# Feature-transformer kernel: four accumulating gathers made plain, slot adds and late weight parts reordered

## The chip, the cores and the metric

One Trainium2 chip, all 8 cores. The batch of 2048 is cut into 256 rows a core, and every core runs the same program with no exchange. The time is device microseconds of the slowest core.

## What is computed

`transform(idx)` sums, for each of 2048 rows, the feature rows of 30 indices (a repeated index counts once) and clips the sum; four dense layers follow.

```python
def transform(idx):                       # idx: 2048 x 30, values below 4476
    feats = _one_hot_features(idx)        # 2048 x 4476, ones where an index occurs
    return jnp.clip(feats @ ft_w.T, -1.0, 1.0)   # ft_w: 512 x 4476
w = transform(white_indices)
b = transform(black_indices)
h = jnp.concatenate([w, b], axis=1)       # 2048 x 1024
h = jax.nn.relu(h @ w1.T + b1)            # 512
h = jax.nn.relu(h @ w2.T + b2)            # 256
h = jax.nn.relu(h @ w3.T + b3)            # 128
out = (h @ wo.T + bo).squeeze(-1)         # 2048
```

## The kernel before

A core has two sides (white, black) of 256 rows, so four blocks of 128 rows. Three blocks go by matmul, the fourth (`GATHERED_BLOCK`) by indirect DMA.

**The three blocks by matmul.** VectorE compares codes with indices (line 357) into one-hot tables, 24 groups in all; TensorE multiplies them (`count`, line 503) to counts; ScalarE turns each group's counts into 0 or 1 in `multihot` (line 450, `place_multihot`). `onehots_ready` counts VectorE's compared groups, `multihot_ready` ScalarE's copies. Then TensorE multiplies `multihot` with the feature weights. These come in 43 tiles of 128 rows (35 of `ft_w`, 8 of `w1`) in 22 pairs, by 22 DMAs (chunks) of SyncE's queue, 512 KB each but the last. To keep fp32 accuracy each pair is split: the high part (rounded to fp32r, line 460 on ScalarE, or line 366 on VectorE for the pairs in `HIGH_AFTER`) and the low part (the rest, line 249, VectorE, `make_low`). TensorE multiplies with both (line 508): first the high parts of tiles 0 to 11 among the counts, then their low parts, then tiles 12 to 29 with high and low part of each for all three blocks, then the last five tiles block by block (blocks 0, 2, 1). The high and low parts lie in rings of 12 tiles (`RING`): a high part waits on `tile_used`. The staging ring has 16 tiles: chunk c waits for low part c - 8.

**The gathered block.** GpSimd issues 30 indirect DMAs (line 287), each of one feature row of 512 fp32 for each of 128 rows, into 10 slots of `sums`: two kept (0, 1) and eight others (2 to 9). An accumulating gather (`again`) adds into the slot and waits for what is in it; a plain one overwrites it. `GATHER_PLAN` before: gathers 0 to 9 plain, 10 to 17 accumulating, 18 to 29 plain. Two neighbouring slots are one fill: VectorE adds them to the kept two (`add_slots`, line 386), and only then are they gathered into again. Before there are 10 fills. Gathers 2 to 9 wait also for a count of groups (`GATHERED_BEHIND`, line 302).

**Order on VectorE.** A list written out by hand: low parts 0 to `EARLY_PAIRS` - 1 (21 of them), with eight adds in front of those that `ADDED_BEFORE` names; then clips of blocks 0 and 2 (line 406), the last two adds, the low parts of the transposed blocks (line 399), the low part of the last pair, the clip of block 1, the sum of the two kept slots (line 420) and its clip. Every engine works in order, so what stands behind a wait waits too.

**The end.** TensorE transposes each clipped block (`turn`, line 585, in the order block 0, 2, 1, gathered), ScalarE and VectorE split it into parts (lines 478 and 399), and layer 1 follows (line 609), then layers 2 (lines 648 and 639), 3 (658) and the output (664). The high copies of the pairs from `EARLY_PAIRS` on run on ScalarE behind the second transposed block.

Of the kernel before, what the change touches and what calls it, by code (L numbers as in the profile page):

```python
# [14 lines left out]
HIGHS = -(-FEATURES // TILE)  # L15
# [10 lines left out]
KEPT = 2  # L26
SLOTS = 8


GATHER_PLAN = [(slot, False) for slot in range(KEPT + SLOTS)]  # L30
GATHER_PLAN += [(KEPT + slot, True) for slot in range(SLOTS)]
GATHER_PLAN += [(KEPT + number % SLOTS, False) for number in range(ACTIVE - len(GATHER_PLAN))]
assert len(GATHER_PLAN) == ACTIVE

# [38 lines left out]
RING = 12  # L73
PAIR = 2
PAIRS = -(-TILES // PAIR)
FIRST_PAIRS = RING // PAIR
LAST_TILES = 5

EARLY_PAIRS = (HIGHS - LAST_TILES + RING) // PAIR

HIGH_BEFORE = {4: 0, 6: 1, 9: 2, 13: 3, 20: 5}

HIGH_AFTER = {18: 4}

ADDED_BEFORE = {8: 1, 10: 1, 12: 1, 14: 1, 16: 1, 17: 1, 19: 1, 20: 1}

FIRST_ORDER, SECOND_ORDER, THIRD_ORDER = [*range(8)], [8, 9], [10, 11]

# [5 lines left out]

MARKED_FIRST = 12

GATHERED_BEHIND = {2: 4, 3: 8, 4: 10, 5: 14, 6: 16, 7: 18, 8: 22, 9: 24}

MARKED_AFTER = 14

# [3 lines left out]
def nnue_kernel(nc, indices, code_table, gather_indices, unit_matrix, weight_tiles, feature_rows, w2, w3,  # L106
# [4 lines left out]
    with ExitStack() as ctx:  # L111
# [85 lines left out]
        onehots_ready = sem("onehots_ready")  # L197
# [85 lines left out]
        def _(pool):  # L283
# [15 lines left out]
            pool.wait_ge(row_steps, 4)  # L299
            for number in range(1, ACTIVE):  # L300
                if number in GATHERED_BEHIND:
                    pool.wait_ge(onehots_ready, GATHERED_BEHIND[number])
                slot, again = GATHER_PLAN[number]
                if number == MARKED_FIRST:
                    pool.wait_ge(row_steps, 8)
                before = sum(slot == other for other, _ in GATHER_PLAN[:number])
                if again:
                    pool.wait_ge(gathered[slot], 16 * before)
                elif before:

                    filled = [fill for fill, (first, _, at) in enumerate(FILLS)
                              if first - (first - KEPT) % 2 == slot - (slot - KEPT) % 2 and at < number - number % 2]
                    pool.wait_ge(slots_added, filled[-1] + 1)
                gather(number, rows_wanted)

        @block.vector
        def _(dve):
# [78 lines left out]
            def make_hidden0_low(i):  # L396
                to = positions_of(TURN_ORDER[i])
                dve.wait_ge(hidden0_high_made, i + 1)
                nc.vector.tensor_tensor(hidden0_low[to], turned[i % 2].rearrange("p (m n) -> p m n", n=TILE),
                                        hidden0_high[to].bitcast(F32), ALU.subtract).then_inc(hidden0_low_made, 1)  # L400

            def clip(i):
                dve.wait_ge(transform_done, i + 1)
                if i >= 2:
                    dve.wait_ge(block_turned, i - 1)
                nc.vector.tensor_scalar(clipped[i % 2][:, :], transform[:, TURN_ORDER[i], :], 1.0, -1.0,  # L406
                                        ALU.min, ALU.max).then_inc(transform_clipped, 1)


            clip(0)  # L410
            clip(1)
            for fill in range(added, len(FILLS)):
                add_slots(fill)
            make_hidden0_low(0)
            make_hidden0_low(1)
            for pair in range(EARLY_PAIRS, PAIRS):
                make_low(pair)
            clip(2)
            dve.wait_ge(slots_added, len(FILLS))
            nc.vector.tensor_tensor(sums[:, 0, :], sums[:, 0, :], sums[:, 1, :], ALU.add).then_inc(slots_added, 1)  # L420
            dve.wait_ge(slots_added, len(FILLS) + 1)
            nc.vector.tensor_scalar(sums[:, 0, :], sums[:, 0, :], 1.0, -1.0, ALU.min, ALU.max).then_inc(sums_clipped, 1)
            make_hidden0_low(2)
            make_hidden0_low(3)

            dve.wait_ge(last_weights_loaded, 32)
            nc.vector.tensor_copy(w2_high, w2_sb[:, :, :]).then_inc(w2_parts_made, 1)
# [291 lines left out]
```

## Time and profile before

| | us |
|---|---|
| runs, median of 3 | 102.83 (102.32 to 103.03) |
| the profiled execution | 101.41 |
| its span, slowest core (core 4) | 99.7 |
| spans of the 8 cores | 94.7 to 99.7 |
| TensorE busy | 90.0 (90%) |
| VectorE busy | 67.0 (67%) |
| ScalarE busy | 42.7 (43%) |
| GpSimd busy | 48.0 (48%) |
| moved by DMA | 20.28 MB, 203 GB/s over the span |

The profile is of one execution. Engines are named PE (TensorE), PEld (its weight loads), DVE (VectorE), ACT (ScalarE), POOL (GpSimd), SP (SyncE). Times in its views are us from the span's start. "[x <-E Ly]" behind an instruction says that its engine stood idle x us before it, and what ended that. q0 is GpSimd's DMA queue, q1 that of SyncE. A timeline row with "x6" merges six instructions in a row.

### The profile page before, as it was taken

How to read it: one execution, taken by the hardware profiler on the slowest of the kernel's cores; microseconds unless marked ns; L12 is line 12 of the kernel's file. 1: busy time of each engine (PE TensorE's matmuls, PEld its weight loads, DVE VectorE, ACT ScalarE, POOL GpSimd, SP SyncE). 2: the span in 40 equal slices, each digit the busy share in tenths (PEclk: the TensorE clock that was granted, in tenths of full speed). 3: DMA queues.
4: the chain of work that ended last, by engine and by line, in shares of the span. 5: the costliest groups of instructions: out<-in, count | busy, mean ns of one | idle time of the engine just before them, and what ended most of it. 6: DMA issues, size and time to landing. Idle time of an engine off the chain costs nothing.

```text
span 99.7 us, 1312 instructions; the slowest of 8 cores (94.7 to 99.7 us)
## 1 busy us (share of the span) xinstructions
PE 90.0 (90%) x475; PEld 70.7 (71%) x475; DVE 67.0 (67%) x91; ACT 42.7 (43%) x61; POOL 48.0 (48%) x37
## 2 busy tenths in 40 slices
PE   4998959999989999999999999997509999999982
PEld 1355737667568888888888888884308899999970
DVE  0599999986996063493908576959999861563720
ACT  3126998875960178833334444440002402204342
POOL 7734997884688888787430708265600000000000
PEclk9999995799999999999999999999965599999999
DMA  1899999998678999999999999995437000000000
GB/s 45 149 306 286 309 322 327 310 341 268 155 270 222 279 270 289 295 300 286 288 303 296 349 275 317 293 326 173 118 94 245 25 0 0 0 0 0 0 0 7
DMA packets 7216, 20.28 MB, mean 203 GB/s; under 512 B 1336, under 2 KB 1833, under 8 KB 7209
## 3 DMA queue, kind: packets, MB, share of 16 engines
q1 hardware_dynamic: 4162, 12.18, 38.7%
q0 software_dynamic: 2912, 7.87, 30.2%
q10 hardware_dynamic: 135, 0.13, 0.4%
q8 instruction: 4, 0.07, 0.2%
q14 instruction: 3, 0.02, 0.1%
HBM read 20.18 MB, written 0.00 MB: 202 GB/s over the span
## 4 chain that ended last, share of the span: by engine, by line
DMA 34%; PE 22%; DVE 18%; issue 11%; POOL 10%; ACT 1%; ACTq 0%; DVEq 0%; POOLq 0%
DMA sums<-feature_rows_dram,rows_wanted 34%; PE banks L609 11%; POOL sums L287 8%; DVE high_hot L357 5%; DVE low_hot L357 4%; PE banks L508 4%; DVE sums L386 4%; DVE low_part L249 3%; PE banks L585 3%; PE banks L648 2%; POOL later L295 1%; PE banks L639 1%; PE banks L658 1%; POOL later L293 1%; DVE clipped L406 1%
## 5 line engine op out<-in xcount | busy, mean ns | idle before, releaser
L287 POOL DMA_INDIRECT sums<-feature_rows_dram,rows_wanted x29 | 44.3, 1526 | 22.2 <-DVE sums L386 11.3
L508 PE MATMUL banks<-high_part,multihot 128*128 128x512 f32 x105 | 36.0, 429 | 1.0 <-ACT multihot L450 1.0
L460 ACT ACTIVATE high_part<-stage 128x1024 fp32r<-128x1024 f32 (+1 forms) x21 | 21.9, 1042 | 21.9 <-PE banks L508 21.9
L508 PE MATMUL banks<-low_part,multihot 128*128 128x512 f32 x105 | 30.4, 399 | 0.6 <-DVE low_part L249 0.6
L249 DVE TENSOR_TENSOR low_part<-stage,high_part 128x1024 fp32r<-128x1024 f32 (+1 forms) x22 | 25.5, 1194 | 4.3 <-ACT high_part L460 4.1
L508 PEld LDWEIGHTS banks<-high_part,multihot 128*128 128x128 f32 x105 | 20.9, 201 | 5.9 <-ACT multihot L450 1.7
L508 PEld LDWEIGHTS banks<-low_part,multihot 128*128 128x128 f32 x105 | 20.3, 194 | 5.2 <-DVE low_part L249 1.0
L386 DVE TENSOR_TENSOR sums<-sums 128x1024 f32<-128x1024 f32 x10 | 12.2, 1223 | 11.4 <-DMA sums<-feature_rows_dram,rows_wanted 11.4
L450 ACT ACTIVATE multihot<-banks 128x560 fp32r<-128x560 f32 x24 | 14.5, 645 | 7.5 <-PE banks L503 7.0
L503 PE MATMUL banks<-high_hot,low_hot 120*128 120x140 f16 x96 | 16.4, 306 | 0.9 <-issue 0.3
L503 PEld LDWEIGHTS banks<-high_hot,low_hot 120*128 120x128 f16 x96 | 9.3, 121 | 6.5 <-issue 3.8
L357 DVE TENSOR_TENSOR high_hot<-codes,high 120x1120 f16<-120x1120 f16 (+1 forms) x13 | 9.0, 690 | 1.3 <-PE banks L503 0.9
L478 ACT ACTIVATE hidden_high<-banks 128x512 fp32r<-128x512 f32 x4 | 2.4, 599 | 16.5 <-PE banks L585 16.5
L526 PE MATMUL banks<-zeros 128*128 128x512 f16 x21 | 7.9, 485 | 1.4 <-POOL zeros L292 1.4
L609 PE MATMUL banks<-hidden_high,high_part 128*128 128x256 f32 x32 | 8.6, 287 | 0.0
L609 PE MATMUL banks<-hidden_high,low_part 128*128 128x256 f32 x32 | 8.4, 280 | 0.0
L357 DVE TENSOR_TENSOR low_hot<-codes,low 120x1024 f16<-120x1024 f16 (+1 forms) x13 | 8.3, 638 | 0.0
L609 PE MATMUL banks<-hidden_low,high_part 128*128 128x256 f32 x32 | 7.1, 281 | 0.0
L489 ACT ACTIVATE stage<-banks,bias 128x256 f32<-128x256 f32 (+1 forms) x8 | 3.2, 419 | 7.8 <-PE banks L609 5.1
L609 PEld LDWEIGHTS banks<-hidden_high,low_part 128*128 128x128 f32 x32 | 6.0, 189 | 0.0
L609 PEld LDWEIGHTS banks<-hidden_high,high_part 128*128 128x128 f32 x32 | 6.0, 188 | 0.0
L585 PE MATMUL banks<-identity,clipped 128*128 128x128 f32 x12 | 2.8, 375 | 3.5 <-DVE clipped L406 3.5
(41 smaller groups left out, 44.4 us busy)
## 6 DMA issues: line engine op xcount, KB each, us to landing
stage<-weight_tiles_dram SPq DMA_DIRECT2D x21, 512.0 KB, 9.7
w_sb<-w_dram SPq DMA_DIRECT2D x1, 512.0 KB, 3.9
sums<-feature_rows_dram,rows_wanted POOLq DMA_INDIRECT x29, 10.6
stage<-weight_tiles_dram SPq DMA_DIRECT2D x1, 256.0 KB
codes<-codes_dram ACTq DMA_DIRECT2D x1, 131.2 KB, 2.4
w_sb<-w_dram SPq DMA_DIRECT2D x1, 128.0 KB, 3.9
codes<-codes_dram SPq DMA_DIRECT2D x1, 120.0 KB
identity<-identity_dram SPq DMA_DIRECT2D x1, 64.0 KB
```

The source lines that it names most:

```text
L249: return engine.tensor_tensor(low_part[:, in_ring(pair, RING), :], stage[:, in_ring(pair, STAGE_RING), :], high_part[:, in_ring(pair, RING ...
L287: nc.gpsimd.indirect_dma_start(out=sums[:, slot, :], out_offset=None, in_=feature_rows, in_offset=bass.IndirectOffsetOnAxis(ap=rows[:, num ...
L357: last = nc.vector.tensor_tensor(hot[:, slots, :, :], table.unsqueeze(1).to_broadcast(shape), wanted[:, quads].rearrange("p (g q) -> p g q ...
L386: nc.vector.tensor_tensor(sums[:, 0:KEPT, :], sums[:, 0:KEPT, :], sums[:, slot:slot + 2, :], ALU.add).then_inc(slots_added, 1)
L450: nc.scalar.activation(multihot[:, :, g * GROUP_COLUMNS:(g + 1) * GROUP_COLUMNS].rearrange("p h (q b) -> p h q b", b=QUAD), count_ring[:, ...
L460: nc.scalar.activation(high_part[:, in_ring(pair, RING), :], stage[:, in_ring(pair, STAGE_RING), :], ACT.Copy).then_inc(high_made, 1)
L489: nc.scalar.activation(to, source, ACT.Relu, bias=bias[:, column:column + 1]).then_inc(layer_read, 1)
L503: last = nc.tensor.matmul(count_ring[:, g % COUNT_RING, q, 0:COUNTS], low_hot[:, g % HOT_RING, :, q], high_hot[:, g % HOT_RING, :, q], sta ...
L508: return nc.tensor.matmul(transform[:, b, :], multihot[:, tile, b * TILE:(b + 1) * TILE], part[:, tile % RING, :], start=tile == FIRST_ORD ...
L526: nc.tensor.matmul(transform[:, 0, :], zeros[:, 0:TILE], zeros[:, :], start=True, stop=True)
L585: last = nc.tensor.transpose(turned[i % 2][:, m * TILE:(m + 1) * TILE], source[:, m * TILE:(m + 1) * TILE], identity[:, :])
L609: last = nc.tensor.matmul(layer1[:, t, 0:ROWS], part[:, tile % RING, t * TILE:(t + 1) * TILE], hidden[:, side, m, :], stop=final, start=si ...
```

## The change

- The accumulating gathers are those into slots 6 to 9 alone (numbers 10 to 13); 14 to 29 are plain. The fills become 12, so two adds more.
- `ADDED_BEFORE` names low parts 0, 1, 6, 8, 10, 12, 13, 15, 16, 18: ten adds stand ahead of the clips, two behind the third clip.
- `EARLY_PAIRS` is 19: the low parts of pairs 19 and 20 move behind the clips (and behind the sum of the kept slots), their high copies on ScalarE behind the second transposed block. The clip of block 1 now comes ahead of the last two adds.
- The high copy of pair 1 moves from ScalarE (ahead of group 6) to VectorE (behind group 10).
- Gathers 2 to 9 wait for `multihot_ready` (ScalarE's copies) at other counts.

```diff
--- before.py
+++ after.py
@@ -28,7 +28,7 @@
 
 
 GATHER_PLAN = [(slot, False) for slot in range(KEPT + SLOTS)]
-GATHER_PLAN += [(KEPT + slot, True) for slot in range(SLOTS)]
+GATHER_PLAN += [(KEPT + slot, True) for slot in range(SLOTS // 2, SLOTS)]
 GATHER_PLAN += [(KEPT + number % SLOTS, False) for number in range(ACTIVE - len(GATHER_PLAN))]
 assert len(GATHER_PLAN) == ACTIVE
 
@@ -76,15 +76,15 @@
 FIRST_PAIRS = RING // PAIR
 LAST_TILES = 5
 
-EARLY_PAIRS = (HIGHS - LAST_TILES + RING) // PAIR
-
-
-
-HIGH_BEFORE = {4: 0, 6: 1, 9: 2, 13: 3, 20: 5}
-
-HIGH_AFTER = {18: 4}
-
-ADDED_BEFORE = {8: 1, 10: 1, 12: 1, 14: 1, 16: 1, 17: 1, 19: 1, 20: 1}
+EARLY_PAIRS = (HIGHS - LAST_TILES + RING) // PAIR - 2
+
+
+
+HIGH_BEFORE = {4: 0, 9: 2, 13: 3, 20: 5}
+
+HIGH_AFTER = {10: 1, 18: 4}
+
+ADDED_BEFORE = {0: 1, 1: 1, 6: 1, 8: 1, 10: 1, 12: 1, 13: 1, 15: 1, 16: 1, 18: 1}
 
 FIRST_ORDER, SECOND_ORDER, THIRD_ORDER = [*range(8)], [8, 9], [10, 11]
 
@@ -96,7 +96,7 @@
 
 MARKED_FIRST = 12
 
-GATHERED_BEHIND = {2: 4, 3: 8, 4: 10, 5: 14, 6: 16, 7: 18, 8: 22, 9: 24}
+GATHERED_BEHIND = {2: 2, 3: 5, 4: 7, 5: 10, 6: 12, 7: 15, 8: 18, 9: 21}
 
 MARKED_AFTER = 14
 
@@ -299,7 +299,7 @@
             pool.wait_ge(row_steps, 4)
             for number in range(1, ACTIVE):
                 if number in GATHERED_BEHIND:
-                    pool.wait_ge(onehots_ready, GATHERED_BEHIND[number])
+                    pool.wait_ge(multihot_ready, GATHERED_BEHIND[number])
                 slot, again = GATHER_PLAN[number]
                 if number == MARKED_FIRST:
                     pool.wait_ge(row_steps, 8)
@@ -409,19 +409,21 @@
 
             clip(0)
             clip(1)
+            make_hidden0_low(0)
+            make_hidden0_low(1)
+            clip(2)
             for fill in range(added, len(FILLS)):
                 add_slots(fill)
-            make_hidden0_low(0)
-            make_hidden0_low(1)
-            for pair in range(EARLY_PAIRS, PAIRS):
-                make_low(pair)
-            clip(2)
             dve.wait_ge(slots_added, len(FILLS))
             nc.vector.tensor_tensor(sums[:, 0, :], sums[:, 0, :], sums[:, 1, :], ALU.add).then_inc(slots_added, 1)
             dve.wait_ge(slots_added, len(FILLS) + 1)
             nc.vector.tensor_scalar(sums[:, 0, :], sums[:, 0, :], 1.0, -1.0, ALU.min, ALU.max).then_inc(sums_clipped, 1)
+            make_low(EARLY_PAIRS)
+            make_low(EARLY_PAIRS + 1)
             make_hidden0_low(2)
             make_hidden0_low(3)
+            for pair in range(EARLY_PAIRS + 2, PAIRS):
+                make_low(pair)
 
             dve.wait_ge(last_weights_loaded, 32)
             nc.vector.tensor_copy(w2_high, w2_sb[:, :, :]).then_inc(w2_parts_made, 1)
```

## Rows read from the trace of the kernel before

**Rows 1.** Page, 40 slices of 2.49 us (clock, DMA) and its chain by engine

```profile
PEclk9999995799999999999999999999965599999999
DMA  1899999998678999999999999995437000000000
...
DMA 34%; PE 22%; DVE 18%; issue 11%; POOL 10%; ACT 1%; ACTq 0%; DVEq 0%; POOLq 0%
```

**Rows 2.** Cores view: span and mean granted TensorE clock

```profile
core 3: 95.9 us, clock 0.982
core 4: 99.7 us, clock 0.949
...
core 7: 99.3 us, clock 0.981
```

**Rows 3.** Waits view, core 4: who waited for whom, total, times, longest

```profile
DVE sums L386 <- DMA sums<-feature_rows_dram,rows_wanted: 11.4, 6, 3.1
...
PE banks L585 <- DVE clipped L406: 3.5, 1, 3.5
```

**Rows 4.** Timeline of PE, core 4: start, us, engine, line, op, [idle before <-releaser]

```profile
14.32 0.49 PE L508 MATMUL banks<-high_part,multihot 128*128 128x512 f32 x1 [1.04 <-ACT multihot L450]
...
41.81 0.84 PE L508 MATMUL banks<-low_part,multihot 128*128 128x512 f32 x3
...
68.42 0.50 PE L508 MATMUL banks<-low_part,multihot 128*128 128x512 f32 x1 [0.61 <-DVE low_part L249]
...
74.70 1.11 PE L585 MATMUL banks<-identity,clipped 128*128 128x128 f32 x4 [3.49 <-DVE clipped L406]
...
80.40 0.28 PE L609 MATMUL banks<-hidden_high,high_part 128*128 128x256 f32 x1
```

**Rows 5.** Timeline of PE, core 3, around the first turns

```profile
73.22 0.66 PE L585 MATMUL banks<-identity,clipped 128*128 128x128 f32 x4 [3.45 <-DVE clipped L406]
...
76.47 0.28 PE L609 MATMUL banks<-hidden_high,high_part 128*128 128x256 f32 x1
```

**Rows 6.** Timeline of DVE, core 4

```profile
18.89 0.69 DVE L366 CAST high_part<-stage 128x1024 fp32r<-128x1024 f32 x1
...
24.67 6.89 DVE L249 TENSOR_TENSOR low_part<-stage,high_part 128x1024 fp32r<-128x1024 f32 x6
35.69 2.58 DVE L249 TENSOR_TENSOR low_part<-stage,high_part 128x1024 fp32r<-128x1024 f32 x2 [4.12 <-ACT high_part L460]
41.36 1.23 DVE L386 TENSOR_TENSOR sums<-sums 128x1024 f32<-128x1024 f32 x1 [3.10 <-DMA sums<-feature_rows_dram,rows_wanted]
...
57.85 1.23 DVE L386 TENSOR_TENSOR sums<-sums 128x1024 f32<-128x1024 f32 x1 [1.72 <-DMA sums<-feature_rows_dram,rows_wanted]
...
66.00 1.23 DVE L386 TENSOR_TENSOR sums<-sums 128x1024 f32<-128x1024 f32 x1 [1.42 <-DMA sums<-feature_rows_dram,rows_wanted]
...
73.96 1.28 DVE L406 TENSOR_SCALAR clipped<-banks 128x512 f32<-128x512 f32 x2
```

**Rows 7.** Timeline of POOL, core 4: gathers 2, 9, 10, 11 and 28

```profile
8.89 6.95 POOL L287 DMA_INDIRECT sums<-feature_rows_dram,rows_wanted  x1 [2.59 <-DVE low_hot L357]
...
25.52 1.18 POOL L287 DMA_INDIRECT sums<-feature_rows_dram,rows_wanted  x1 [1.33 <-issue]
27.01 2.60 POOL L287 DMA_INDIRECT sums<-feature_rows_dram,rows_wanted  x1 [0.30 <-issue]
29.91 1.93 POOL L287 DMA_INDIRECT sums<-feature_rows_dram,rows_wanted  x1 [0.31 <-issue]
...
68.00 1.18 POOL L287 DMA_INDIRECT sums<-feature_rows_dram,rows_wanted  x1 [1.35 <-DVE sums L386]
```

**Rows 8.** Timeline of ACT, core 4: high copy of pair 1, last four multihot copies

```profile
12.14 1.07 ACT L460 ACTIVATE high_part<-stage 128x1024 fp32r<-128x1024 f32 x1
...
26.89 2.23 ACT L450 ACTIVATE multihot<-banks 128x560 fp32r<-128x560 f32 x4
```

**Rows 9.** Chain of work in order of time, 83 to 85 us, core 4

```profile
83.84 1.42 PE banks L609 x12
```

## Prediction

> **What bounds the kernel now.** I read the page first, then the cores, the waits, and the timelines of the engines that wait. The page's slices [rows 1] show DMA at nine tenths from about 2 to 67 us, TensorE's clock below full twice, and a chain of work in which gathers' DMA holds 34% and PE 22%: the gather stream (30 indirect DMAs by GpSimd, q0) and the weight stream (q1) share a full DMA. The cores [rows 2] end between 95.9 and 99.7 us of those listed; core 4 is the slowest, and all else here is core 4 unless named. In its waits [rows 3] VectorE stands 11.4 us for gathers in front of slot adds, and TensorE 3.5 us for a clip. The second comes of the first: VectorE works in order, so a low part (or a clip) behind an add waits for that add's gathers.
>
> TensorE's timeline [rows 4] gives the price in three places: 1.04 us at 14.32 (for ScalarE's multihot copy of group 7), 0.61 us at 68.42 (for a low part), 3.49 us at 74.70 (for clip 0, which VectorE reached at 73.96 [rows 6] behind eight adds and 21 low parts). After the last of these TensorE is at half clock: from turn 0 to the first product of layer 1 it takes 80.40 - 74.70 = 5.70 us, while core 3, which also waited 3.45 us but kept its clock, takes 76.47 - 73.22 = 3.25 us [rows 5]. So on core 4 the late clip costs 3.49 + 2.45 = 5.9 us.
>
> **The change, part by part.** The sum is made against the profiled execution: span 99.7 us on core 4, run 101.41 us. The median of the three runs, 102.83 us, is 1.4% above that run; I carry a difference in us over to it.
>
> *Early front.* The high copy of pair 1 leaves ScalarE (1.07 us at 12.14 [rows 8], ahead of the copies of groups 6 and 7) for VectorE, where such a copy takes 0.69 us [rows 6]. TensorE's wait for group 7's copy, 1.04 us [rows 4], is as long as what leaves, so I take it as gone: -1.0. VectorE's later compares slip by 0.6 us; where TensorE has no slack to them (groups 14 and 15, behind the second marking) up to 0.6 of the 1.0 comes back. Range of this term -1.0 to -0.4; on core 4, slow at that point anyway, -1.0.
>
> *When gather 10 can go.* It is the first accumulating gather in both kernels. It must follow gather 9 on GpSimd, and gather 9 now waits for 21 ScalarE copies in place of 24 compared groups. Copy 21 is the first of the four that start at 26.89 and last 2.23 us [rows 8], so it ends at 27.5, or 26.5 with the front's 1.0 us. GpSimd starts 0.77 us after its releaser (add ended 67.23 [rows 6], gather 28 at 68.00 [rows 7]), takes 1.18 us for a gather like number 9 and 0.30 us to the next [rows 7]. Gather 10 thus starts at 26.5 + 0.8 + 1.2 + 0.3 = 28.7 us; before it was 27.01: 1.7 us later.
>
> *What now stands behind it.* Before, the add that needs gathers 10 and 11 is add 0, in front of low part 8; it started at 41.36, 14.35 us after gather 10 started, and low parts 6 and 7 had gone ahead of it at 35.69 [rows 6]. Now fills 0 and 1 are plain, their adds sit before low parts 0 and 1, and the add that needs gathers 10 and 11 is number 2, **before low part 6**. With the same 14.35 us it starts at 43.1. An add and a low part take about 1.15 us each in a row (6.89 us for six [rows 6]), so low part 6 is ready at 45.4. TensorE wants it at 41.81 [rows 4], or 40.8 with the front's gain. That is a new wait of 4.6 us: **+4.6**. Behind it in VectorE's queue are low part 7 and all others; GpSimd waits for add 2 with gather 18, the weight queue for low part 6 with chunk 14. The disputed price is the 14.35 us. From below: GpSimd's own work on gathers 10 and 11 is 2.60 + 0.31 + 1.93 = 4.84 us [rows 7], which would give no wait at all. From above: 14.35 + 3.2 (third rival). I take the measured value, because DMA is as full then as before: six weight chunks are released by low parts 0 to 5 in both.
>
> *Two adds earlier, two low parts later.* Before the clips VectorE has 8 adds + 21 low parts = 29 now, and 10 + 19 = 29 after: nothing is saved in number. What changes is the end: after low part 6 at 45.4 come 12 low parts and 7 adds, 19 x 1.15 = 22 us, so VectorE can be done at 67.3. TensorE, from low part 6 to the last of block 0, needs 68.42 - 0.61 - 41.81 = 26.0 us [rows 4], so 71.4. Four us of slack, if the gathers keep up: two accumulating pairs go by each 5.5 us ((57.85 - 41.36) / 3), plain ones each 4.1 us ((66.00 - 57.85) / 2) [rows 6], and of the ten pairs behind the first fills only two still accumulate. So the waits for the low part and the clip go: **-0.6 - 3.5 = -4.1**, and with them the slow clock there: **-2.4**. If that slack is gone, up to 3.5 comes back (fourth rival).
>
> *Clock after the new wait.* TensorE's clock fell after 3.49 us idle on core 4 and stayed full after 3.45 us on core 3. After 4.6 us I expect it to fall. The earlier dip, after the 1.04 us wait, is 5 and 7 tenths in two slices of 2.49 us [rows 1], 0.8 x 2.49 = 2.0 us of lost work; the late one, 6, 5 and 5 tenths, 3.5 us. Bounds 0 and +3.5; I take the single dip, **+2.0**, since the matmuls around low part 6 are dense and the chip had recovered from the first dip among such matmuls.
>
> *The tail.* Low parts of pairs 19 and 20 and their high copies now run behind the clips. VectorE does clip 2, two adds, the sum and its clip (0.6 + 2.3 + 0.7 + 0.4 = 4.0 us, estimated from the adds' 1.15 us and half-size forms), then low part 19, ready about 5.2 us after block 1 is done. TensorE has 24 + 12 products of layer 1 at 1.42 us a dozen and two turns, 4.3 + 0.9 = 5.2 us [rows 9], before it needs it: **+0.2**, range 0 to +1. ScalarE's two more copies lie beside the first 24 products. Twelve slot adds in place of ten change nothing else; the last gather is number 29 as before.
>
> *The weights.* Chunk 14 and those behind wait for low part 6 and later, so they start some 8 us later than before. ScalarE makes high part 14 long before TensorE's turn for it (five pairs, 13.6 us at 2.72 us a pair), which covers it; if not, it shows as waits for a high part. The Trainium skill, DMA: Bandwidth & Descriptors, section Queues, rings and completion order, says that each DMA engine goes round its queues packet by packet. No row here shows packets, and the sum is the same with or without it.
>
> Sum: 99.7 - 1.0 + 4.6 - 4.1 - 2.4 + 2.0 + 0.2 = 99.0 us, 0.7 below before. On the runs' median: 102.83 - 0.7 = **102.1 us**. By its own terms this case spans 100.3 to 103.9 (front +0.6, clock -2.0 to +1.5, tail +0.8, cores that differ).
>
> **The rivals.**
>
> *Gathers 10 and 11 land early enough.* Adds 0 and 1 hold low parts 0 and 1 back, so weight chunks come to the DMA a little later, and the 14.35 us shrink to about 10. Then low part 6 is in time, the new wait and its dip go, and core 4 would end at 99.7 - 1.0 - 4.1 - 2.4 + 0.2 = 92.4. Another core would then be last (core 7 is at 99.3 [rows 2]), and one dip of 2.0 us is likely somewhere: about 94.4, so 97.5 on the median. For it: gather 10's GpSimd time is 2.60 us of 14.35. Against: four to six chunks are queued in either kernel.
>
> *GpSimd is held by VectorE.* Adds 0 and 1 and low parts 0 to 5 form one unbroken run of 6.89 + 2.3 = 9.2 us, until about 33.5. Gather 2 took 6.95 us beside VectorE's unbroken compares where others take 0.95 to 1.18 [rows 7]. If gather 10 is held likewise it ends at 34.5 in place of 28.7 + 2.6 = 31.3: 3.2 us more wait at low part 6. That gives 99.0 + 3.2 = 102.2, so **105.3 us, slower**. It decides against the forecast's sign once the wait at low part 6 is longer than about 5.3 us. Against: before, gather 10 took only 2.60 us within the run that began at 24.67 [rows 6, 7]. The Trainium skill, SBUF — State Buffer, section Who interferes with whom, says that a VectorE instruction with two SBUF inputs contends with a GpSimd one that reads SBUF and that the first to start holds the pair. By that rule gather 10 would be held as told; the trace agrees for gather 2 only, if that is its cause.
>
> *The clips stay late, as 29 operations stand ahead of them as before.* The change then doesn't do what it says: plain gathers are no sooner there, because late weights share the DMA. Half of the 3.5 us and the dip come back on top: 99.0 + 1.8 + 1.2 = 102.0, so about 105.1.
>
> **How the numbers follow.** Forecast 0.52, gathers early 0.25, GpSimd held 0.15, clips late 0.08. Within 1% (about 1.0 us, what a measurement here can tell from no change) is 101.8 to 103.9. Of the forecast's 0.52, 0.22 lie below, 0.21 within, 0.09 above. Faster 0.22 + 0.25 = 0.47, rounded 0.46; same 0.21; slower 0.09 + 0.15 + 0.08 = 0.32, rounded 0.33. The range 97.3 to 105.4 leaves out half of the early case and half of the two slow ones.
>
> **What would show it.** Right: gather 10 starts near 28.7; VectorE stands idle some 9 us before its third add; TensorE waits 3 to 5 us for the low part at its first tile behind the ring (tile 12), with low clock after it; no wait for a clip. Wrong: VectorE's third add starts before 40, or TensorE still waits for clip 0, or gather 10's row is far above 2.6 us. The forecast is wrong as a whole if no engine waits near 41 us.

## The result, and the profile after

The changed kernel takes **103.67 us** (median of 5 runs, 103.00 to 103.99); the kernel before, run beside it, 102.32 us (5 runs, 101.77 to 103.03). In some executions the cores of one half of the chip run at a lower clock: medians and ranges here are over all runs, ratios with an interval over the undisturbed ones. The ratio is 1.030, 95% interval 1.016 to 1.044: slower, where I had forecast 102.1 us and thought faster likelier. How much slower is less sure. The two medians above stand 1.3% apart, and a later batch gave 1.013 (1.008 to 1.019), so 1.3% is the safer figure. The profiled execution of after took 103.0 us, its span 101.3 us. In its code, lines behind 433 stand two further down (the product is L510, the turn L587, ScalarE's copies L452 and L462).

The cores of after, span and clock, to be read against [rows 2]:

```profile
core 4: 97.9 us, clock 0.983
core 5: 100.1 us, clock 0.983
core 6: 100.1 us, clock 0.966
core 7: 101.3 us, clock 0.966
```

Core 4, the slowest before, gained 1.8 us. Core 7 lost 2.0 us and is last now. Core 4 first, TensorE's timeline around tile 12 and at the first turn:

```profile
39.64 0.84 PE L510 MATMUL banks<-high_part,multihot 128*128 128x512 f32 x3
44.92 1.65 PE L510 MATMUL banks<-low_part,multihot 128*128 128x512 f32 x3 [4.44 <-DVE low_part L249]
...
74.74 0.60 PE L587 MATMUL banks<-identity,clipped 128*128 128x128 f32 x4
```

and the same of core 7:

```profile
42.47 0.84 PE L510 MATMUL banks<-high_part,multihot 128*128 128x512 f32 x3
46.80 0.98 PE L510 MATMUL banks<-low_part,multihot 128*128 128x512 f32 x3 [3.49 <-DVE low_part L249]
...
74.08 0.50 PE L510 MATMUL banks<-low_part,multihot 128*128 128x512 f32 x1 [0.40 <-DVE low_part L249]
...
78.09 0.66 PE L587 MATMUL banks<-identity,clipped 128*128 128x128 f32 x4
```

The forecast's shape is there: a new wait for a low part at tile 12, and no wait at the clip, where [rows 4] and [rows 5] had 3.5 us. The wait stands on all eight cores, 3.3 to 5.3 us. VectorE's and GpSimd's timelines on core 4 show its cause:

```profile
27.75 5.76 DVE L249 TENSOR_TENSOR low_part<-stage,high_part 128x1024 fp32r<-128x1024 f32 x5
42.51 1.22 DVE L386 TENSOR_TENSOR sums<-sums 128x1024 f32<-128x1024 f32 x1 [9.00 <-DMA sums<-feature_rows_dram,rows_wanted]
43.65 2.35 DVE L249 TENSOR_TENSOR low_part<-stage,high_part 128x1024 fp32r<-128x1024 f32 x2
```

```profile
26.85 1.79 POOL L287 DMA_INDIRECT sums<-feature_rows_dram,rows_wanted  x1 [2.58 <-ACT multihot L452]
28.95 2.62 POOL L287 DMA_INDIRECT sums<-feature_rows_dram,rows_wanted  x1 [0.30 <-issue]
```

Gather 10 starts at 28.95 (forecast 28.7), its add at 42.51 (forecast 43.1), low part 6 behind it. On cores 5 and 7 GpSimd looks otherwise (first fence core 7, gathers 9, 10 and 13; second fence VectorE of core 7):

```profile
28.58 5.26 POOL L287 DMA_INDIRECT sums<-feature_rows_dram,rows_wanted  x1 [4.42 <-ACT multihot L452]
34.11 1.59 POOL L287 DMA_INDIRECT sums<-feature_rows_dram,rows_wanted  x1 [0.27 <-issue]
...
41.96 1.54 POOL L287 DMA_INDIRECT sums<-feature_rows_dram,rows_wanted  x1 [2.62 <-DMA sums<-feature_rows_dram,rows_wanted]
```

```profile
27.26 5.76 DVE L249 TENSOR_TENSOR low_part<-stage,high_part 128x1024 fp32r<-128x1024 f32 x5
44.39 1.22 DVE L386 TENSOR_TENSOR sums<-sums 128x1024 f32<-128x1024 f32 x1 [11.37 <-DMA sums<-feature_rows_dram,rows_wanted]
```

Two things happen to gather 9 there. It starts late, at 28.6 against 26.9 on core 4, since it waits for ScalarE's copy 21. ScalarE's timeline of core 7 shows that copy (first of the last four) behind a high copy and a copy that itself waited for TensorE's counts:

```profile
25.70 0.64 ACT L452 ACTIVATE multihot<-banks 128x560 fp32r<-128x560 f32 x1 [1.65 <-PE banks L505]
26.23 1.05 ACT L462 ACTIVATE high_part<-stage 128x1024 fp32r<-128x1024 f32 x1
27.18 2.21 ACT L452 ACTIVATE multihot<-banks 128x560 fp32r<-128x560 f32 x4
```

And it lasts 5.26 us, where a plain gather took 1.18 us [rows 7]. It ends at 33.84, 0.82 us after VectorE's run of low parts ends (27.26 + 5.76 = 33.02); on core 5 it is 28.49 + 5.36 = 33.85, against the same 33.02. So gather 10 starts at 34.1, five us later than on core 4. It is fast then (1.59 us), its add starts 1.9 us later than core 4's, and three gathers further on GpSimd waits 2.62 us for data.

**The books, core by core.** The end is cut at two points of TensorE's timeline: where it wants the low part of tile 12 (start of that row less its wait), and turn 0. All in us, after less before:

| term | forecast (core 4) | core 4 | core 7 | mean of 8 |
|---|---|---|---|---|
| tile 12's low part wanted | -1.0 | -1.3 | +1.3 | -0.5 |
| new wait there | +4.6 | +4.4 | +3.5 | +4.3 |
| other waits up to turn 0 | -4.1 | -4.1 | -4.0 | -3.0 |
| the rest up to turn 0 (clock) | +2.0 | +1.0 | +2.1 | +1.6 |
| turn 0 to the end | -2.2 | -1.8 | -0.9 | -0.9 |
| sum | -0.7 | -1.8 | +2.0 | +1.5 |

On core 4 the six numbers agree with the forecast within 1.1 us. The mean over the cores has another sign, for two reasons: the cost (new wait and clock, 5.9) is near the 6.6 that was forecast and falls on every core, and the saving that was read from core 4 (6.3) is 3.9 on average.

Each column compares one execution with one other, and the first line differs between executions by more than the change moves it: cores reach tile 12 at 40.4 to 43.4 us in before, 39.9 to 43.5 in after and 39.9 to 44.5 in after's repeat (experiment 7). On core 7 of after, TensorE waited 1.4 and 0.6 us for ScalarE's copies at 26.5 and 28.0 us, and its granted clock was 0.60 from 28 to 32 us, where core 4 had 1.00. Why the front runs late on some cores is open. The mean is firmer: in the later batch the mean span of the eight cores was 97.7 us before and 99.0 changed, the slowest core's 99.9 and 101.4 (over the runs that its ratio uses).

### The profile page after: what moved, and what is told of

The parts are those of the page before. It is cut to its first block, busy times and chain, and to the rows that moved or that the text cites. A ratio compares the mean times of both kernels' runs of the same rounds, so it can differ in the third digit from the quotient of the medians.

```text
span 101.3 us, 1316 instructions; the slowest of 8 cores (97.4 to 101.3 us)
## 1 busy us (share of the span) xinstructions
PE 90.8 (90%) x475; PEld 71.0 (70%) x475; DVE 69.6 (69%) x94; ACT 41.7 (41%) x60; POOL 51.3 (51%) x37
## 3 DMA queue, kind: packets, MB, share of 16 engines
q1 hardware_dynamic: 4162, 12.18, 40.4%
## 4 chain that ended last, share of the span: by engine, by line
DVE 27%; DMA 23%; PE 22%; issue 14%; POOL 8%; ACT 3%; DVEq 0%; ACTq 0%; POOLq 0%
DMA sums<-feature_rows_dram,rows_wanted 23%; DVE low_part L249 8%; PE banks L611 7%; DVE high_hot L357 5%; POOL sums L287 5%; PE banks L505 5%; DVE low_hot L357 5%; PE banks L510 4%; DVE sums L386 4%; PE banks L650 2%; ACT multihot L452 1%; POOL later L295 1%; PE banks L587 1%; DVE repeated L327 1%; DVE marks L321 1%
## 5 line engine op out<-in xcount | busy, mean ns | idle before, releaser
L287 POOL DMA_INDIRECT sums<-feature_rows_dram,rows_wanted x29 | 47.5, 1638 | 21.2 <-ACT multihot L452 7.9
L510 PE MATMUL banks<-high_part,multihot 128*128 128x512 f32 x105 | 35.7, 430 | 0.1
L510 PE MATMUL banks<-low_part,multihot 128*128 128x512 f32 x105 | 30.7, 404 | 3.9 <-DVE low_part L249 3.9
L462 ACT ACTIVATE high_part<-stage 128x1024 fp32r<-128x1024 f32 (+1 forms) x20 | 20.5, 1035 | 25.1 <-PE banks L510 23.4
L386 DVE TENSOR_TENSOR sums<-sums 128x1024 f32<-128x1024 f32 x12 | 14.7, 1221 | 20.2 <-DMA sums<-feature_rows_dram,rows_wanted 18.5
L510 PEld LDWEIGHTS banks<-low_part,multihot 128*128 128x128 f32 x105 | 20.4, 195 | 9.3 <-DVE low_part L249 5.1
L510 PEld LDWEIGHTS banks<-high_part,multihot 128*128 128x128 f32 x105 | 21.3, 204 | 4.7 <-ACT multihot L452 0.4
L452 ACT ACTIVATE multihot<-banks 128x560 fp32r<-128x560 f32 x24 | 14.5, 640 | 8.6 <-PE banks L505 7.5
L528 PE MATMUL banks<-zeros 128*128 128x512 f16 x21 | 8.9, 543 | 1.4 <-POOL zeros L292 1.4
L528 PEld LDWEIGHTS banks<-zeros 128*128 128x128 f16 x21 | 2.7, 133 | 4.5 <-issue 3.0
```

The source lines that it names most:

```text
L287: nc.gpsimd.indirect_dma_start(out=sums[:, slot, :], out_offset=None, in_=feature_rows, in_offset=bass.IndirectOffsetOnAxis(ap=rows[:, num ...
L386: nc.vector.tensor_tensor(sums[:, 0:KEPT, :], sums[:, 0:KEPT, :], sums[:, slot:slot + 2, :], ALU.add).then_inc(slots_added, 1)
L452: nc.scalar.activation(multihot[:, :, g * GROUP_COLUMNS:(g + 1) * GROUP_COLUMNS].rearrange("p h (q b) -> p h q b", b=QUAD), count_ring[:, ...
L462: nc.scalar.activation(high_part[:, in_ring(pair, RING), :], stage[:, in_ring(pair, STAGE_RING), :], ACT.Copy).then_inc(high_made, 1)
L510: return nc.tensor.matmul(transform[:, b, :], multihot[:, tile, b * TILE:(b + 1) * TILE], part[:, tile % RING, :], start=tile == FIRST_ORD ...
L528: nc.tensor.matmul(transform[:, 0, :], zeros[:, 0:TILE], zeros[:, :], start=True, stop=True)
```

## The experiments

"Theory" below: the add that needs gathers 10 and 11 stands ahead of low part 6, and all that makes gather 10 late (ScalarE's gate, GpSimd held beside VectorE's run) shows as TensorE's wait. Rival: the slower end comes from another part of the change (the front, the late parts, the plain gathers).

**1. The adds later.** After, with the adds of fills 2 and 3 two low parts and one low part later.

```diff
-ADDED_BEFORE = {0: 1, 1: 1, 6: 1, 8: 1, 10: 1, ...}
+ADDED_BEFORE = {0: 1, 1: 1, 8: 1, 9: 1, 10: 1, ...}
```

> The changed kernel with adds 2 and 3 moved from before low parts 6 and 8 to before low parts 8 and 9; gates and all else as changed. If the wait of VectorE for gathers 10 and 11 in front of low part 6 is what the change costs, TensorE's wait at tile 12 (3.3 to 5.3 us on the eight cores) and the clock dip after it go, and the slowest core ends 4 to 6 us sooner than with the change, 96 to 97 us. If GpSimd's late gather 9 is what costs, cores 5 and 7 stay last, and no more than 1 to 2 us is won.

101.83 us (100.22 to 102.66, 5 runs) against 103.12 us for before (13 runs), 1.3% below it; for an interval the runs are too few. The one wait of 4.3 us (mean) at tile 12 became several of 0.3 to 2.5 us behind it, 2.2 us per core up to turn 0. The placing of the add was worth about 2 us of wait, less than the 4 to 6 us that I had expected: the slowest core of the profile ended at 98.5 us, not at 96 to 97.

**2. The gates of before.** After, with gathers 2 to 9 waiting for VectorE's compared groups again.

```diff
-GATHERED_BEHIND = {2: 2, 3: 5, 4: 7, 5: 10, 6: 12, 7: 15, 8: 18, 9: 21}
+GATHERED_BEHIND = {2: 4, 3: 8, 4: 10, 5: 14, 6: 16, 7: 18, 8: 22, 9: 24}
...
-                    pool.wait_ge(multihot_ready, GATHERED_BEHIND[number])
+                    pool.wait_ge(onehots_ready, GATHERED_BEHIND[number])
```

> The changed kernel with gathers 2 to 9 again waiting for VectorE's compared groups, as before the change; adds as changed. If GpSimd's gather 9, held 5.3 us on cores 5 and 7 when it starts inside VectorE's unbroken run, sets the slowest core, no gather 9 takes over 2 us, and the slowest core falls from 101.3 to about 98.5 to 99.5 us. If the wait in front of low part 6 alone counts, gather 10 starts 1.5 us sooner, the wait shrinks from about 4.4 to about 3 us, and the kernel is 1 to 1.5 us faster than changed, no more.

100.00 us (98.76 to 105.92, 5 runs), ratio to before 0.967 (0.954 to 0.981). Gather 9 starts at 25.0 to 25.6 on seven cores and takes at most 2.0 us, and TensorE waits 0 to 2.3 us at tile 12 on six; these six end at 94.0 to 97.1 us. The profile caught the run of 105.92 us, and its core 6 is the plainest sight of the hold. GpSimd (gathers 8, 9, 10) and VectorE of core 6:

```profile
25.32 10.38 POOL L287 DMA_INDIRECT sums<-feature_rows_dram,rows_wanted  x1 [3.16 <-DVE low_hot L357]
36.01 0.94 POOL L287 DMA_INDIRECT sums<-feature_rows_dram,rows_wanted  x1 [0.30 <-issue]
37.26 1.59 POOL L287 DMA_INDIRECT sums<-feature_rows_dram,rows_wanted  x1 [0.30 <-issue]
```

```profile
21.35 0.69 DVE L366 CAST high_part<-stage 128x1024 fp32r<-128x1024 f32 x1 [1.50 <-DMA stage<-weight_tiles_dram]
...
29.13 5.76 DVE L249 TENSOR_TENSOR low_part<-stage,high_part 128x1024 fp32r<-128x1024 f32 x5
47.62 1.23 DVE L386 TENSOR_TENSOR sums<-sums 128x1024 f32<-128x1024 f32 x1 [12.73 <-DMA sums<-feature_rows_dram,rows_wanted]
```

VectorE ran without a gap from 21.35 to 34.89; gather 8 started in it and ended at 35.70, 0.81 us behind its end. TensorE then waited 7.59 us at tile 12. Core 5 waited 5.34 us there without a hold: its gather 10 waited 1.65 us for data and started at 29.09.

**3. Both**, in two batches.

> Both edits at once on the changed kernel. If the two causes add up, no engine waits near 41 us and the clips are not waited for: 95 to 97 us, the fastest so far, 6% below the changed kernel. If the clip comes late once TensorE no longer waits in the middle, the wait in front of turn 0 is back at 2 to 3.5 us and the time is that of the kernel before, 102 us.

> The changed kernel with the adds later and the gates of before, without gaps, again and in the same batch as the version with gaps. If the gaps matter only where a hold would have hit, the medians of the two agree within 0.5% here and this one spreads more (a run above 103 us among ten); if the gaps cost what their self-waits take (4 waits of 0.1 to 0.2 us each on VectorE), this one is up to 0.5 us faster.

First 100.31 us (100.08 to 104.52, 4 runs; before 103.12), then 98.58 us (97.85 to 100.33, 6 runs), ratio to before 0.968 (0.960 to 0.975). TensorE's waits up to turn 0 fell to 2.0 us per core in the first and 1.4 us in the second. The two edits together gain more than either, but less than the 95 to 97 us that I had expected.

**4. The front alone.** Before, with pair 1's high copy on VectorE.

```diff
-HIGH_BEFORE = {4: 0, 6: 1, 9: 2, 13: 3, 20: 5}
-HIGH_AFTER = {18: 4}
+HIGH_BEFORE = {4: 0, 9: 2, 13: 3, 20: 5}
+HIGH_AFTER = {10: 1, 18: 4}
```

> The kernel before with one part of the change alone: the high copy of pair 1 by VectorE behind group 10. By the prediction's first term TensorE's wait of 1.04 us for group 7's copy goes and 0.4 to 1.0 us is won up to the low parts, but then the clip is what TensorE waits for, so that wait grows by as much and the time stays within 0.5 us of before. If VectorE's added 0.6 us delays the compares, TensorE waits 0.7 us for low_hot at group 14 and the gain is 0.4 us or less.

102.59 us (10 runs), ratio 0.998 (0.993 to 1.003): nothing. The 1.04 us wait [rows 4] is gone; waits of 0.5 to 0.8 us for group 14's compare (low_hot, at 18.4 to 19.0 us) stand in its place, and the clip was late all the same.

**5. The gates alone.** Before, with after's `GATHERED_BEHIND` and ScalarE's count.

> The kernel before with one part of the change alone: gathers 2 to 9 wait for ScalarE's copies at the changed counts. If late gates are what costs, gather 10 starts 1.5 us later or more, add 0 with it, and the clip too: TensorE's wait in front of turn 0 grows and the kernel is 1 to 2 us slower than before. If they cost only together with add 2 in front of low part 6, it is within 0.5 us of before.

102.81 us (10 runs) against 102.15 (19 runs), ratio 1.006 (1.000 to 1.012). Gather 10 starts at 28.5 to 29.7 on the eight cores, as on most of after, and no gather behind number 2 is held. The gates alone cost 0.6%, between my two expectations: add 0, which waits for gather 10, stands ahead of low part 8 here, and VectorE has low parts 6 and 7 to do before it. TensorE has no wait at tile 12 and at most 0.8 us for low part 8.

**6. Is it VectorE's run that holds gather 9?** Before, with gather 9 made to start inside the run; then the same with four gaps in the run (VectorE waits for its own last low part between low parts 1 to 5).

```diff
+                if number == 9:
+                    pool.wait_ge(low_made, 2)
...
+                if 0 < pair < RING // PAIR:
+                    dve.wait_ge(low_made, pair)
```

> The kernel before, with gather 9 made to start inside VectorE's unbroken run of low parts 0 to 5 on every core (it waits for low part 1 as well). If GpSimd's descriptor work is held by VectorE until the run ends, gather 9 takes 4 to 5 us on most of the eight cores and ends 0.8 us behind the run, as on cores 5 and 7 of the changed kernel. If the 5.3 us there had another cause (its late start alone, the DMA's backlog), it takes 1 to 2 us everywhere.

> The same kernel as gather 9 in the run, but each of low parts 1 to 5 first waits for the one before it, which leaves a gap of a few hundredths of a us between them. If VectorE's back-to-back two-input instructions are what holds GpSimd, it gets in at the first gap: no gather 9 above 2.2 us. If the hold depends on VectorE being busy at all, or on the DMA, gather 9 takes as long as in the run without gaps.

One run each, 102.46 and 101.79 us, so only their rows count here. Without gaps, core 7's GpSimd, with VectorE's run from 26.66 to 33.56:

```profile
29.77 1.19 POOL L287 DMA_INDIRECT sums<-feature_rows_dram,rows_wanted  x1 [5.29 <-DVE low_part L249]
31.24 2.63 POOL L287 DMA_INDIRECT sums<-feature_rows_dram,rows_wanted  x1 [0.27 <-issue]
```

and with gaps, core 7 again:

```profile
28.11 1.32 POOL L287 DMA_INDIRECT sums<-feature_rows_dram,rows_wanted  x1 [3.90 <-DVE low_part L249]
29.70 1.62 POOL L287 DMA_INDIRECT sums<-feature_rows_dram,rows_wanted  x1 [0.27 <-issue]
```

My expectation of a long hold fell: started inside the run, gather 9 took 1.19 us on all cores. So a start inside the run is not enough for it. But gather 9 was not free of VectorE either. On core 7 it started 0.84 us into VectorE's third low part (28.93, from 26.66 and 1.14 us for each) and ended 0.81 us behind that low part's end (28.93 + 1.22 = 30.15; the gather ended at 30.96). The same holds in the other profiles of this case: 139 gathers 8 and 9 started while VectorE did a low part or a slot add, and 136 of them, 0.94 to 2.0 us long, ended 0.80 to 0.85 us behind the end of that one instruction. The other three are the held ones of after and of its repeat: 5.3 us long, they ended as far behind the end of the whole run. So the usual case is a wait for one VectorE instruction, and a hold is the rare case in which GpSimd misses every boundary between two until VectorE pauses. The gaps shortened gather 10 from 2.6 to 1.6 us; gather 11 became longer, 2.2 us for 1.5.

**7. The gaps in the changed kernel**, in one batch, and in a second with the changed kernel beside it.

> The changed kernel with the gaps in VectorE's run of low parts 1 to 5 and nothing else. If the hold of gather 9 on some cores sets its slowest core, gather 9 takes under 2.2 us on all cores and the kernel is 1 to 2 us faster than changed (about 102). The wait in front of tile 12 stays at 3.5 to 5 us, since its cause is the order. If the hold costs nothing on the critical path, the time stays at the changed kernel's, 1.3% above before.

> The changed kernel itself, in one batch with the two below, so that they can be compared with it directly. 103 to 104 us, 1 to 2% above before. If the hold of gather 9 is common where ScalarE's copy 21 is late (cores 4 to 7), the profile shows it again on one or more of these cores (5 us or more, ending 0.8 us behind VectorE's run); if it was a rare accident of one profile, no core shows it and yet the time is the same.

> The changed kernel with the four gaps in VectorE's run of low parts, as before. If the hold sets the time of the changed kernel in most runs, this is 1.5 us faster than it in the same batch (101.5 to 102.5). If the gaps only shorten GpSimd's accumulating gather 10 (2.6 to 1.6 us) and the hold is rare, it is 0.3 to 0.8 us faster.

With gaps 102.00 us (10 runs; before 102.15) and, in the second batch, 101.60 us (12 runs), ratio to before 0.993 (0.987 to 1.000). The changed kernel there: 103.26 us (6 runs), ratio 1.013 (1.008 to 1.019). So the gaps are worth 1.6% by the medians (101.60 to 103.26) and 2.0% by the two ratios. The profile of the changed kernel caught the hold again, on its slowest core of that run, core 3 (101.4 us). I had expected it on cores 4 to 7; in this batch cores 0 to 3 had the late copy:

```profile
28.53 5.31 POOL L287 DMA_INDIRECT sums<-feature_rows_dram,rows_wanted  x1 [4.38 <-ACT multihot L452]
```

With gaps no gather behind number 2 took over 2.65 us on any core in either profile, though on cores 6 and 7 of the first batch gather 9 started at 28.5 and 28.6 us. That is 40 core profiles with experiments 6 and 10, without a hold; without gaps, 4 of 56 cores of changed kernels had one, which fits gaps that remove it, without showing it. Core 7 there (two more lines in the code, so L454):

```profile
28.62 0.94 POOL L287 DMA_INDIRECT sums<-feature_rows_dram,rows_wanted  x1 [4.40 <-ACT multihot L454]
29.83 1.59 POOL L287 DMA_INDIRECT sums<-feature_rows_dram,rows_wanted  x1 [0.27 <-issue]
```

Most of the gain is not the hold. Gather 10 takes 1.6 us on 14 of the 16 cores where it took 2.6 on most, and TensorE's wait at tile 12 falls on cores that had no hold: on cores 4 to 7 of the second batch from 4.1 to 4.9 us (changed) to 2.7 to 3.5 us (with gaps). The mean of eight fell from 3.9 to 2.5 us. I had expected that wait to stay.

**8. One number.** After, with gather 9 let go three copies earlier.

```diff
-GATHERED_BEHIND = {2: 2, 3: 5, 4: 7, 5: 10, 6: 12, 7: 15, 8: 18, 9: 21}
+GATHERED_BEHIND = {2: 2, 3: 5, 4: 7, 5: 10, 6: 12, 7: 15, 8: 18, 9: 18}
```

> The changed kernel with one number changed: gather 9 waits for ScalarE's copy 18, as gather 8 does, in place of copy 21. Gather 9 then starts at about 24.5 us on all cores and gather 10 at about 26, 2.5 us earlier than in the changed kernel on core 4 and more on cores 5 to 7. If the late gate is the loss, TensorE's wait at tile 12 falls from 4.4 to about 2 us and the time to 100 to 101 us. If the hold is the larger part, gather 9 or 10, now started within VectorE's compares and the long run behind them, can be held on some cores (5 to 9 us long), and the time stays at 102.5 us or above.

**99.29 us** (98.52 to 99.77, 7 runs), ratio to before 0.980 (0.974 to 0.986); against the changed kernel of the same batch that is 3.3% less by the ratios (0.980 and 1.013), 3.8% by the medians. I had expected 100 to 101 us. GpSimd, VectorE and TensorE of core 4:

```profile
24.46 1.43 POOL L287 DMA_INDIRECT sums<-feature_rows_dram,rows_wanted  x1 [0.30 <-issue]
26.19 2.62 POOL L287 DMA_INDIRECT sums<-feature_rows_dram,rows_wanted  x1 [0.30 <-issue]
```

```profile
39.30 1.24 DVE L386 TENSOR_TENSOR sums<-sums 128x1024 f32<-128x1024 f32 x1 [6.29 <-DMA sums<-feature_rows_dram,rows_wanted]
```

```profile
41.74 0.96 PE L510 MATMUL banks<-low_part,multihot 128*128 128x512 f32 x3 [1.82 <-DVE low_part L249]
```

Gather 10 starts 2.8 us sooner than in after, its add 3.2 us sooner, and the wait at tile 12 falls from 4.4 to 1.8 us (1.8 to 2.9 on cores 4 to 7, where the changed kernel of the same batch had 4.1 to 4.9). Cores 0 to 3 have no wait there, but they also reach tile 12 late, at 44.9 to 45.6 us. On six cores the stretch to turn 0 then takes 28.3 to 28.6 us without its waits, as before the change; on cores 5 and 6 it takes 30.1 us. Letting one gather go earlier was enough to turn slower into faster, so the plain gathers are not what made the changed kernel slower.

**9. The late parts alone.** Before, with `EARLY_PAIRS` less two and after's order behind the second clip; the eight accumulating gathers, ten fills and the old gates stay.

```diff
-EARLY_PAIRS = (HIGHS - LAST_TILES + RING) // PAIR
+EARLY_PAIRS = (HIGHS - LAST_TILES + RING) // PAIR - 2
...
-ADDED_BEFORE = {8: 1, 10: 1, 12: 1, 14: 1, 16: 1, 17: 1, 19: 1, 20: 1}
+ADDED_BEFORE = {8: 1, 10: 1, 12: 1, 14: 1, 16: 1, 17: 1, 18: 1}
```

> The kernel before with only the late part of the change: the low parts of pairs 19 and 20 and their high copies behind the clips, the third clip ahead of the last adds. The eight accumulating gathers, the ten fills and the gates on VectorE's groups stay; seven adds stand ahead of the clips, three behind. If the late clip of before (3.5 us of TensorE's wait at turn 0) is owed to the number of operations ahead of it, this alone takes most of it: 28 - 2 operations of about 1.15 us stand ahead instead of 29, so the wait falls to 0 to 1 us on all cores and the time to 98 to 100 us. If the clips were late because the gathers were (VectorE waits for them in front of adds, and the accumulating ones are slow), then VectorE still waits in front of its last adds ahead of the clips, the wait at turn 0 stays at 1 to 2.5 us, and the time stays within 1% of before's.

99.18 us (97.88 to 102.04, 4 runs) against 101.95 (11 runs), 2.7% below; for an interval the runs are too few. TensorE of core 4, first turn and the turn of the gathered block:

```profile
70.97 0.66 PE L587 MATMUL banks<-identity,clipped 128*128 128x128 f32 x4
...
80.01 0.66 PE L587 MATMUL banks<-identity,sums 128*128 128x128 f32 x4 [0.93 <-DVE sums L420]
```

Turn 0 comes at 69.1 to 72.8 us on the eight cores (before 71.3 to 75.2), with no wait above 0.6 us at it and none at tile 12; up to 1.7 us of waits for a low part stand at 67 to 70 us. This one part alone brings more than the 0.7 us that the whole was forecast to gain; three adds behind the clips cost 0.9 us at the last turn.

**10. The gates back with gaps, and all three repairs.** After with the edits of 2 and 6; and with those of 1, 2 and 6.

> The changed kernel with the gates of before (VectorE's groups, counts 4 to 24) and with a self-wait of VectorE between low parts 1 to 5, so that its run there has gaps. With the gates alone put back, one core of eight had gather 8 held for 10.4 us and ended at 104.2 us, the others at 94 to 99. If that hold was GpSimd waiting for a gap in VectorE's run, then no gather after number 2 takes above 3 us here on any core, gather 10 starts at 26.5 to 28.5 on all cores, no core ends above 99.5 and the time is 99 to 100.5 us. If the hold has another cause, a gather of 5 us or more can turn up again within 24 to 36 us, with a core above 102.

> The changed kernel with all three repairs: the adds that need gathers 10 to 13 ahead of low parts 8 and 9 instead of 6 and 8, the gates of before, and the gaps in VectorE's run. If the three losses add up (the add ahead of low part 6, the late gate, the hold), TensorE waits less than 2 us in one piece for a low part between 38 and 50 us on every core, the spans are 94 to 98 us and the time 98.5 to 100.5 us, the fastest of all, faster than before by 2% or more. If what is left is bounded by the gather stream alone, it equals the version with the gates put back and is 100 to 101 us.

99.63 us, ratio 0.976 (0.970 to 0.981), and **98.05 us** (97.30 to 98.41), ratio 0.960 (0.955 to 0.965), 6 runs each. The second is the fastest of all. Its cores 4 to 7:

```profile
core 4: 94.5 us, clock 1.000
core 5: 96.5 us, clock 0.982
core 6: 95.6 us, clock 1.000
core 7: 95.6 us, clock 0.982
```

No gather behind number 2 is held in either profile. With the adds back ahead of low part 6 (99.63), TensorE still waits up to 4.1 us at tile 12; two low parts later no wait of TensorE's is above 1.1 us, and the median falls by another 1.6 us. Against the version without gaps (98.58, 97.85 to 100.33) the gaps bring 0.5 us of median and a spread of 1.1 us in place of 2.5 us; the intervals of the two overlap.

## Why the prediction was wrong

*What bounds the kernel.* Right: gather stream, weight stream, and adds that hold the low parts and clips back.

*Early front, -1.0.* TensorE wants tile 12 earlier by 1.3 us on core 4, 0.5 on average, later by 1.3 on core 7, and the front alone gained nothing (0.998). That 0.6 of the gain can come back at groups 14 and 15 was in the range; the waits of 0.5 to 0.7 us there are it.

*When gather 10 can go, 28.7.* Right on core 4 (28.95) and within 0.2 us on cores 0 to 3 (28.4 to 28.5); 30.1 on core 6 and 34.1 on cores 5 and 7. The sum 26.5 + 0.8 + 1.2 + 0.3 (28.75 before rounding) holds only where copy 21 comes early and gather 9 isn't held. On core 4 gather 9 took 1.79 us, not 1.2. The step saw the 1.7 us of delay and carried it into the +4.6; how much of the whole hangs on it (3 to 4 us, experiment 8) it did not ask.

*The new wait, +4.6.* Right in place and cause, 4.4 on core 4, 4.3 on average. The disputed 14.35 us from gather 10's start to the add were 13.3 to 14.3 on six cores. On the two cores with the hold they were 10.3 and 10.6, which is why 5 us of hold cost the add only 1.9 us.

*Late waits gone, -0.6 - 3.5 = -4.1, and their slow clock, -2.4.* **This is the term that failed, with the step that makes the sum on one core**: "Sum: 99.7 - 1.0 + 4.6 - 4.1 - 2.4 + 2.0 + 0.2 = 99.0 us" was taken as the time of the kernel. It was core 4's time, and there even a little high (97.9). But core 4 paid most for the late clip and what came with it: all waits from tile 12 to turn 0 were 4.1 us there and 3.0 on average (core 7 had 4.4, core 6 none), and only core 2 had as slow a stretch behind turn 0 (25.2 us; core 4 25.0, the others 22.7 to 24.2). Core 3 turned fast, as [rows 5] showed. The cost falls on all eight. Nor is core 4 the last as a rule: in 60 further executions of the kernel before it was the slowest core in two. A saving that is read from the slowest core is more than the other seven will give, and the next slowest (core 7, 99.3 us [rows 2]) needed its own sum. The prediction had named that core, but only in a rival. With that core's own waits (0.9 and 3.5 us, which the change took) and the 0.9 us that its stretch behind turn 0 gave, it is 99.3 - 1.0 + 4.6 - 4.4 + 2.0 - 0.9 = 99.6 us: no gain. (The 0.9 was known only afterwards.) The rest of its 101.3 us is mostly the late reach of tile 12, +1.3 where -1.0 was forecast, which this sum has not got either. The measured 103.67 us lies inside the 100.3 to 103.9 that the forecast's own case was given, so the sign failed and not the width; and that range is narrower than its terms, which reach 105.0 when all are at their upper ends.

*Clock, +2.0.* 1.0 on core 4, 2.1 on core 7, 1.6 on average; the page of after shows two dips on core 7, the first at 28 to 33 us, ahead of tile 12, the second behind the new wait:

```profile
PEclk9999999999958999999579999999999999999999
```

*The tail, +0.2.* The wait is right: TensorE waits 0.2 us for low part 19, on all cores. From turn 0 to the end it is 23.1 to 23.2 us everywhere, where before it was 22.7 to 25.2, so against the fastest tail of before the cost is about 0.5 us.

*Rivals.* The early gathers did not happen. "GpSimd is held by VectorE" did, on cores 5 and 7 and on gather 9, not 10: it was 4.1 us longer than the 1.2 us of a plain one, where 3.2 us had been forecast for gather 10. It was given 0.15 as if it excluded the forecast; it came on top of it, on cores that start the gather late. The Trainium skill, SBUF — State Buffer, section Who interferes with whom, says that a GpSimd instruction that reads SBUF and a two-input VectorE instruction contend and that the first to start holds the pair. The 136 gathers of experiment 6 that ended 0.80 to 0.85 us behind the end of one VectorE instruction, the 1.19 us ones among them, agree. The long holds (5.3 us in the changed kernel, 10.38 us in experiment 2) go beyond it, since they ran over several VectorE instructions. The clips were not late.

So the mean span grew by 1.5 us: the new wait and its clock cost 5.9, the waits up to turn 0 that went and the stretch behind it gave back 3.9, and the front 0.5. The wait takes the late add and the late gate together: in the kernel before, where add 0 has two more low parts ahead of it, the same gates cost 0.6%; with add 2 ahead of low part 6, letting gather 9 go earlier gave 3.3%; and moving the add alone brought the changed kernel 1.3% below before.

What stays open: what decides whether a gather that starts inside VectorE's run is held. The three held ones (cores 5 and 7 of after, core 3 of its repeat) started at 28.49, 28.58 and 28.53 us, some 0.1 to 0.2 us behind the start of VectorE's second low part of that run (27.26 us and 1.13 us for each). The instant within a VectorE instruction does not decide alone: in the runs without gaps 41 gathers started 0.03 to 0.24 us behind the start of a low part or a slot add and took 1.8 to 2.0 us, and in experiment 2 gather 8 started 0.2 us behind the start of a compare on all cores, with 1.3 us on seven and 10.38 us on core 6. No run set the instant by itself. What the plain gathers bring by themselves was not run either; all three repairs together are 1.1 us below the late parts alone (98.05 and 99.18 us, same batch).

## What to carry to other kernels

When the time is that of the slowest of several cores, make the sum for the slowest, for the next two and for the mean: savings differ by core, a new wait in the common order falls on all, and which core is last differs between executions. Where an in-order engine has an add that waits for a DMA, count back from the transfer's start what stands behind the add and when that is wanted; two places further down the same add halved the wait (4.3 to 2.2 us per core). A change of several parts is worth taking apart: one part here gave -2.7%, the whole +1.3% (+3.0% by the first ratio), the whole with one number mended -2.0%, and with the add, all gates and the gaps mended -4.0%.

## What was unexpected of the hardware

GpSimd's issue of an indirect DMA can stand still beside an unbroken run of VectorE instructions until that run has its first gap: 5.26, 5.31 and 5.36 us in the changed kernel, 10.38 us in experiment 2, each ending 0.81 to 0.83 us behind the end of the run. Mostly it stands still for one VectorE instruction only: 136 of 139 gathers took 0.94 to 2.0 us, depending on how much of that instruction was left, and ended 0.80 to 0.85 us behind it. Four self-waits lengthened a run of five low parts from 5.76 to between 6.25 and 6.30 us, no hold was seen with them, and the first accumulating gather took 1.6 us in place of 2.6 on most cores of the changed kernel.
